# Graph attention in duos: the second duo's softmax spread over two slots, with a third buffer of masked scores

**Profile.** How to read it: one execution, slowest core, us unless ns; L and a number is a source line. 1 busy time by engine, 2 the same in 40 slices (tenths; PEclk the granted TensorE clock), 3 DMA queues, 4 the chain that set the end, 5 groups by cost and what they waited for, 6 DMA issues and landing times.

```text
span 1027.5 us, 25251 instructions
## 1 busy us (share of the span) xinstructions
PE 930.4 (91%) x8653; PEld 543.2 (53%) x8653; DVE 812.5 (79%) x1308; ACT 754.9 (73%) x2246; POOL 586.4 (57%) x557
## 2 busy tenths in 40 slices
PE   3888999999999999999999999999999999999986
PEld 1444555555555555555555555555555555555553
DVE  6888788887788887788787778887788888777874
ACT  4688876877876877877777867777876777876672
POOL 5476564566554567555567555566555576554361
PEclk9989999999999999999999999999999999999988
DMA  8376876776766766667676666666666667574556
GB/s 234 86 144 139 170 145 151 175 157 143 166 143 151 172 158 157 152 143 160 162 157 157 152 142 162 163 156 158 151 160 144 163 156 169 140 155 106 103 126 152
DMA packets 372999, 156.17 MB, mean 152 GB/s; under 512 B 322137, under 2 KB 372962, under 8 KB 372962
## 3 DMA queue, kind: packets, MB, share of 16 engines
q1 hardware_dynamic: 372944, 155.69, 66.9%
q10 hardware_dynamic: 18, 0.00, 0.0%
HBM read 54.99 MB, written 25.17 MB: 78 GB/s over the span
## 4 chain that ended last, share of the span: by engine, by line
issue 51%; POOL 26%; PE 7%; DVE 7%; ACT 5%; DMA 2%; POOLq 1%; SPq 0%; DVEq 0%; ACTq 0%
POOL h_parts L1099 8%; POOL s L1118 6%; POOL rstd L1080 3%; PE ps_qk L316 3%; POOL rstd L1073 3%; PE ps_m L316 3%; ACT s L582 2%; POOL x_res L1109 2%; DVE s L832 2%; POOL mask L1092 1%; POOL shift L1084 1%; DVE parts L878 1%; POOL shift L1076 1%; DMA w_raw_k<-in_L_gnn_Wk 1%; ACT parts L603 1%
## 5 line engine op out<-in xcount | busy, mean ns | idle before, releaser
L1118 POOL TENSOR_TENSOR s<-s,inv_sums 128x768 f32<-128x768 f32 x122 | 197.1, 1615 | 374.0 <-DVE inv_sums L823 374.0
L582 ACT ACTIVATE s<-s,neg_max 128x128 f32<-128x128 f32 x732 | 283.3, 391 | 10.0 <-DVE neg_max L841 10.0
L316 PE MATMUL ps_m<-w_hi_v,ht 128*128 128x384 f16 x768 | 197.7, 326 | 0.0
L316 PE MATMUL ps_qk<-ht,w_hi_q 128*128 128x512 f16 x576 | 173.6, 383 | 7.7 <-DVE w_lo_q L724 3.4
L316 PE MATMUL ps_qk<-ht,w_hi_k 128*128 128x512 f16 x576 | 172.2, 381 | 0.0
L878 DVE TENSOR_TENSOR parts<-s,parts 128x768 f16<-128x768 f32 x122 | 147.9, 1212 | 28.1 <-ACT parts L603 28.1
L593 ACT ACTIVATE ct_hi<-ps_s 128x768 f16<-128x768 f32 x59 | 47.9, 811 | 126.5 <-PE ps_s L372 126.5
L582 ACT ACTIVATION_READ_ACCUMULATOR s<-s,neg_max 128x1 f32 x732 | 139.8, 191 | 0.0
L1109 POOL TENSOR_TENSOR x_res<-x_res,out_bias 128x768 f32<-128x768 f32 x60 | 129.6, 2159 | 0.7 <-DMA x_res<-in_x 0.5
L316 PE MATMUL ps_m<-w_lo_v,ht 128*128 128x384 f16 x384 | 125.2, 326 | 0.0
L316 PE MATMUL ps_m<-w_hi_f,ct_hi 128*128 128x384 f16 x366 | 120.2, 328 | 2.8 <-DVE ct_lo L975 2.0
(11 more groups left out here) (134 smaller groups left out, 1902.5 us busy)
## 6 DMA issues: line engine op xcount, KB each, us to landing
x_in<-in_x SPq DMA_DIRECT2D x64, 384.0 KB, 3.3
x_res<-in_x SPq DMA_DIRECT2D x64, 384.0 KB, 3.7
out<-y SPq DMA_DIRECT2D x120, 192.0 KB, 2.1
adj_in<-in_adj SPq DMA_DIRECT2D x32, 64.0 KB, 2.7
pt<-parts SPq DMA_TRANSPOSE x128, 3.7
out<-x_res SPq DMA_DIRECT2D x8, 192.0 KB, 2.2
ht<-h_parts SPq DMA_TRANSPOSE x64, 4.6
w_raw_q<-in_L_gnn_Wq SPq DMA_DIRECT2D x1, 576.0 KB, 6.1
```

Source lines behind the costliest of these rows:

```text
L316: last = mm(psum, parts_a[a](i), parts_b[b](i), start=n == 0, stop=n == len(todo) - 1)
L582: last = activation(s[:, b, i, hd, :], s[:, b, i, hd, :], ACT.Exp, bias=neg_max[:, b, i, hd:hd + 1], accum_out=sums[:, b, i, hd:hd + 1])
L1118: nc.gpsimd.tensor_tensor(s[:, b, i, :, :], s[:, b, i, :, :], inv_sums[:, b, i, :].unsqueeze(2).to_broadcast([128, HEADS, NODES]), ALU.mul ...
```

**Starting point.**

- time, median of 3 runs: 1026.38 us (1025.8 to 1027.97)
- the profiled execution: 1029.32 us, span 1027.5 us, granted TensorE clock 0.973
- TensorE matmul (PE) busy: 930.4 us, 91%
- VectorE (DVE): 812.5 us, 79%
- ScalarE (ACT): 754.9 us, 73%
- GpSimd (POOL): 586.4 us, 57%
- DMA: 66.9% of 16 engines on the one queue of loads, stores and transposes

**Task.**

```python
x, adj                                   # (128, 128, 384) f32, (128, 128, 128) bool
h = jnp.maximum(_layernorm(x, axis=-1), 0.0)
q = _heads(h @ Wq + bq); k = _heads(h @ Wk + bk); v = _heads(h @ Wv + bv)
scores = jnp.einsum('bhqd,bhkd->bhqk', q, k) / np.sqrt(HEAD_SIZE)
bias = jnp.where(graph_mask, 0.0, NEG)[:, None]
probs = jax.nn.softmax(scores + bias, axis=-1)
ctx = jnp.einsum('bhqk,bhkd->bhqd', probs, v)
x = x + ctx.reshape(...) @ Wf + bf
```

**Modification.** The masked scores `s` get a third buffer: duos of even number use one, those of odd number take turns with the other two. The small softmax arrays get four buffers. With that the second duo (odd number) reaches into one slot more: its first exponentials stay in the even slot, its second exponentials open ScalarE's next odd slot, beside the scores and contexts, and its normalising, splitting and turning follow there. The first duo's second graph is split in the even slot. Loads of x and of the residual are issued by graph, two for one, and stand among the turns of the queue in another order. Arithmetic and matmuls are the same. The diff, cut to its core:

```diff
-        s = sb("s", [128, 2, 2, HEADS, NODES])
-        neg_max = sb("neg_max", [128, 2, 2, HEADS])
+        s = sb("s", [128, 3, 2, HEADS, NODES])
+        neg_max = sb("neg_max", [128, RING, 2, HEADS])
...
-        def turned_buffer(k):
+        def buffer(k):
             return 0 if k % 2 == 0 else 1 + k // 2
...
@@ SyncE: the queue of loads, turns and stores @@
                 def turn(i):
-                    u, b = t - 1, (k - 1) % 2
+                    u, b, ku = t - 2, k % 2, (k - 2) % RING
...
-                if not static or t != 1 - TURN:
-                    load_x()
-                load_residual()
-                turn_h()
-                for i in range(2):
-                    store(i)
-                    turn(i)
...
+                elif k % 2 == 0:
+                    load_x(0, parts_lo, 2 * (t - 2) + 1)
+                    turn(0)
+                    load_x(1, h_lo_ready, t + TURN + 1)
+                    load_residual(0, v_ps, 2 * t + 2)
+                    turn_h()
+                    load_residual(1, parts_lo, 2 * (t - 2) + 2)
+                    turn(1)
+                    for i in range(2):
+                        store(i, y_ready, 2 * (t - LATE) + 1 + i)
+                else:
+                    load_x(0, h_lo_ready, t + TURN + 1)
+                    load_residual(0, v_ps, 2 * t + 2)
+                    turn_h()
+                    store(0, y_ready, 2 * (t - LATE) + 1)
+                    turn(0)
+                    store(1, parts_lo, 2 * (t - 2) + 2)
+                    turn(1)
+                    load_x(1, h_lo_ready, t + TURN + 1)
+                    load_residual(1, v_ps, 2 * t + 2)
...
@@ ScalarE @@
+                last, older = (k - 1) % RING, (k - 2) % RING
                 if k % 2 == 1:
+                    exponentials(1, t - 2, older, 0)
+                    exponentials(1, t - 2, older, 1)
                     upper_context(0)
                     upper_context(1)
-                exponentials(0, 0)
-                qk_upper(0)
-                exponentials(0, 1)
-                v_upper(0)
-                v_upper(1)
-                exponentials(1, 0)
-                qk_upper(1)
-                exponentials(1, 1)
-                upper_probs(0)
-                if k % 2 == 1:
+                    upper_probs(0, t - 2, older)
+                    exponentials(0, t - 1, last, 0)
+                    qk_upper(0)
+                    exponentials(0, t - 1, last, 1)
+                    v_upper(0)
+                    v_upper(1)
+                    exponentials(1, t - 1, last, 0)
+                    qk_upper(1)
+                    exponentials(1, t - 1, last, 1)
+                    upper_probs(1, t - 2, older)
+                    upper_probs(0, t - 1, last)
                     norm(0)
                     qk_upper(2)
+                    norm(1)
+                    upper_h()
                 else:
+                    qk_upper(0)
+                    upper_probs(1, t - 2, older)
+                    v_upper(0)
+                    v_upper(1)
+                    exponentials(0, t - 1, last, 0)
+                    qk_upper(1)
+                    exponentials(0, t - 1, last, 1)
+                    norm(0)
                     qk_upper(2)
-                    norm(0)
-                upper_probs(1)
-                norm(1)
-                upper_h()
+                    norm(1)
+                    upper_h()
...
@@ VectorE @@
-                def masked_scores(i, u, b):
+                def masked_scores(i, u, ku):
...
-                    wait(dve, parts_lo, 2 * u - 3 + i)
+                    b = ku % 2
+                    wait(dve, parts_lo, (2 * u - 3 if b == 0 else 2 * u - 7) + i)
...
                 if k % 2 == 1:
-                    for i in range(2):
-                        masked_scores(i, t - 1, 0)
-                    for i in range(2):
-                        masked_scores(i, t, 1)
-                    maxima(0, t - 1, 0)
+                    masked_scores(0, t - 1, last)
+                    masked_scores(1, t - 1, last)
+                    masked_scores(0, t, k)
+                    reciprocals(1, t - 2, older)
+                    masked_scores(1, t, k)
+                    maxima(0, t - 1, last)
                     lower_context(0)
                     lower_context(1)
-                    maxima(1, t - 1, 0)
+                    maxima(1, t - 1, last)
+                    reciprocals(0, t - 1, last)
                     qk_lower(0)
-                    reciprocals(0)
                     lower_v(0)
                     lower_v(1)
+                    lower_probs(0, t - 2, older)
+                    residual(0)
+                    reciprocals(1, t - 1, last)
+                    qk_lower(1)
                     spread()
                     spread_done()
-                    residual(0)
+                    residual(1)
                     mean_and_variance()
-                    qk_lower(1)
-                    residual(1)
-                    reciprocals(1)
-                    lower_probs(0)
-                    maxima(0, t, 1)
+                    lower_probs(1, t - 2, older)
+                    lower_probs(0, t - 1, last)
                     qk_lower(2)
-                    lower_probs(1)
+                    maxima(0, t, k)
                 else:
-                    maxima(1, t - 1, 1)
                     qk_lower(0)
-                    reciprocals(0)
                     lower_v(0)
+                    lower_probs(1, t - 2, older)
                     lower_v(1)
                     spread()
+                    reciprocals(0, t - 1, last)
                     spread_done()
                     qk_lower(1)
                     mean_and_variance()
-                    reciprocals(1)
-                    lower_probs(0)
+                    maxima(1, t - 1, last)
                     qk_lower(2)
                     residual(0)
-                    lower_probs(1)
                     residual(1)
...
@@ GpSimd @@
-                biased_x()
                 if not static or t >= 0:
                     lower_h(t + TURN, (k + TURN) % 2)
-                normalised(0)
-                if k % 2 == 0:
+                biased_x()
+                last, older = (k - 1) % RING, (k - 2) % RING
+                if k % 2 == 1:
+                    normalised(1, t - 2, older)
+                    normalised(0, t - 1, last)
+                    normalised(1, t - 1, last)
+                else:
                     mask_of_group()
-                normalised(1)
+                    normalised(0, t - 1, last)
                 factors()
```

More of the change, by code:

```diff
@@ L199, in slot, with load_x, load_residual @@
                 static = isinstance(t, int)
-                def load_x():
-                    if not valid(t + LOAD):
-                        return
+                def load_x(i, semaphore, value):
                     u, r = t + LOAD, (k + LOAD) % RING
[L205 to L211, removed]
+                    if valid(u):
+                        wait(sp, semaphore, value)
+                        sp.dma_start(x_in[:, r, i, :], x_rows[:, bass.ds(2 * u + i, 1), :].rearrange("n g f -> n (g f)")
+                                     ).then_inc(x_loaded[r], 16)
+                def load_residual(i, semaphore, value):
                     u, r = t - 1, (k - 1) % RING
                     if valid(u):
-                        wait(sp, v_ps, 2 * t + 2)
-                        sp.dma_start(x_res[:, r, :, :], x_rows[:, bass.ds(2 * u, 2), :]).then_inc(xr_loaded[r], 16)
+                        wait(sp, semaphore, value)
+                        sp.dma_start(x_res[:, r, i, :], x_rows[:, bass.ds(2 * u + i, 1), :].rearrange("n g f -> n (g f)")
+                                     ).then_inc(xr_loaded[r], 16)
                 def turn_h():
@@ L224, in turn_h, with store @@
                                                h_parts[:, b, :, :].rearrange("p a n -> p (a n)")).then_inc(h_turned[b], 16)
-                def store(i):
+                def store(i, semaphore, value):
                     u = t - LATE
                     if valid(u):
-                        if k % 2 == 1:
-                            wait(sp, parts_lo, 2 * (t - 1) + 1 + i)
-                        else:
-                            wait(sp, y_ready, 2 * u + 1 + i)
+                        wait(sp, semaphore, value)
                         sp.dma_start(out_rows[:, bass.ds(2 * u + i, 1), :].rearrange("n g f -> n (g f)"), y[:, i, :]
@@ L240, in turn @@
                             wait(sp, parts_lo, 2 * u + 1 + i)
-                        sp.dma_start_transpose(pt[:, turned_buffer((k - 1) % RING), i, :, :],
-                                               parts[:, b, i, :, :].rearrange("p a n -> p (a n)")).then_inc(turned[b][i], 16)
-                if not static or t != 1 - TURN:
-                    load_x()
-                load_residual()
-                turn_h()
```

(89 more changed lines are left out.)

25 lines of the change are left out of this document (12 added, 13 removed).

**Estimate beforehand.** The prediction took TensorE to set the pace, with its waits at the even slot's end the time to win. Sum: 1026.4 less 63.3 us of waits plus about 21 us given back is 984 us, range 962 to 1014.

**After the run.** The edit saved 8.4% of the run time.

| | before | after |
|---|---|---|
| time, median | 1026.64 us (4 runs) | 941.3 us (939.24 to 942.01, 4 runs) |
| ratio | | 0.9164, 95% interval 0.9147 to 0.9182 |
| span of the profiled execution | 1027.5 us | 937.4 us |
| TensorE busy | 930.4 us (91%) | 898.2 us (96%) |
| TensorE idle (span less busy) | 97.1 us | 39.2 us |

The forecast was 984 us (962 to 1014). The direction was right, the gain twice as large: 85 us for 42.

What follows compares the result with a forecast made beforehand.

Steps and rivals of the forecast that it cites:

- the price of TensorE's waits: Between 200 and 900 us only TensorE's idle 48 us could be won; three waits over 30 to 980 us counted 63.3 us.
- what the odd slot would give back: Odd slot: work ahead of low parts of q, k and v returns about a third of 63.3 us as TensorE waits.
- The waits would go: End of even slot: TensorE's waits on y (36.4 us), low k (14.9 us) and masked scores (12.0 us) mostly covered.
- Earlier y: Even slot: low part of k and both y come some 1.5 to 2 us earlier, covering y's 1.3 us average wait.
- strongest way to the other side: Fuller odd slot: low v or late transposes cost TensorE over 2.1 us in some 30 pairs; near 1040 us; slower: 0.15.

**Why the prediction was wrong in size and right in direction.**

The forecast was 984 us, the kernel took 941.3 us. Two terms of its sum failed: the price of TensorE's waits, which left out the clock (some 26 us), and what the odd slot would give back (21 us, of which at most 9 came).

**The main cause.** Before, VectorE did two subtractions for the second duo's probabilities between the low part of k, the output rows y and the masking of the scores. TensorE waited for all three at the end of each even slot, 63.3 us in all from 30 to 980 us, and its clock fell to 0.50 behind these waits in about one pair of slots in three (11 times in that stretch). The change takes both subtractions out of that place. The profiled span fell by 90.1 us: 57.9 us of TensorE's idle time (97.1 to 39.2 us) and 32.2 us of its busy time (930.4 to 898.2 us) for the same 8653 matmuls. By the mean granted clock, 0.973 of 1027.5 us against 0.998 of 937.4 us, some 26 of the 32 us are the clock; the other 6 us stay open. What shows the cause is the changed kernel with waits put back: three added VectorE maxima ahead of y, some 2.8 us of work where the two subtractions had taken 2.78 us, made TensorE wait 1.71 and 0.44 us in one even slot, together as long as the 0.44, 1.26 and 0.44 us before the change. The clock came to 0.975 and the time to 1028.97 us, that of before (1028.29 us, timed beside it).

**The waits would go: right.** That these waits bound the kernel, and that they hung on VectorE's work in the even slot, held. Of the three waits 2.5 us are left after the change.

**About a third would be given back in the odd slot: wrong, by some 12 us or more.** The prediction took 21 us off the gain for new waits behind one more subtraction, a reciprocal and a copy ahead of the low parts of q, k and v. All of TensorE's idle time from 30 to 890 us after the change is 9.4 us (860 less 850.65). The prediction counted the work moved into the odd slot and did not set it against the room there: before, ScalarE stood idle for 4.47 us ahead of the contexts and VectorE for 1.55 us ahead of the odd slot's first y. It also misplaced the subtraction, which stands behind the low parts of the first q and of v, and VectorE still waits for TensorE at the y after it:

```profile
493.00 0.75 DVE L849 SCALAR_TENSOR_TENSOR q_lo<-ps_qk,qk_bias,q_hi 128x512 f16<-128x512 f32 x1
493.66 1.01 DVE L919 TENSOR_TENSOR v_lo<-ps_m,v_hi 128x384 f16<-128x384 f32 x2
494.59 0.95 DVE L912 TENSOR_TENSOR parts<-s,parts 128x768 f16<-128x768 f32 x1
496.83 0.62 DVE L838 SCALAR_TENSOR_TENSOR y<-ps_m,unscale,x_res 128x384 f32<-128x384 f32 x1 [1.29 <-PE ps_m L338]
```

The 1.29 us in brackets is idle time of VectorE that ended with a product of TensorE.

**The price of a wait: the term that was missing.** The prediction held that only TensorE's idle time could be won, and its sum took each wait at its face value. 1026.4 less 63.3 is 963 us, with every named wait gone; the kernel ran in 941.3 us, below even that, because the clock gave back some 26 us more. The page of before showed it: a granted clock of 0.973 over 1027.5 us is 27.7 us of lost clock, more than the 22 us between the forecast and its lower bound. The Trainium skill's page "TensorE: Matmul & The Clock Gate", section "A second HAM failure mode: psum-queue depth-cycling", tells of a kernel whose short idle stretches between groups of matmuls were enough to swing the clock. This trace agrees: behind waits of 0.44, 1.26 and 0.44 us the contexts at 501 us ran at 0.50.

**Not every wait costs clock.** With one and two added maxima TensorE was idle for 51.2 and 76.1 us and the clock stayed at 0.996 and 0.995; the step to three added 26.8 us of idle time and 18.9 us of busy time. With both subtractions moved into the odd slot of the kernel before, and two buffers, TensorE was idle for 92.5 us, nearly as long as before, at 0.993: there the waits stood before and behind the contexts and not together. And in the kernel before itself the next pair of slots had waits of 0.44, 1.26 and 0.42 us, and its contexts ran at 1.00. What exactly makes the clock fall these runs do not settle.

**Earlier y: half of the mechanism.** The prediction put first that both y come earlier. That alone is worth next to nothing: with only the second y put ahead of the subtraction, TensorE waited 10.4 us on y (before 36.4) but 71.3 us on the masked scores (before 12.0), and the kernel took 1118.35 us. Some 37 us of these waits (1.24 us in each of 30 slots, an estimate) came from the subtraction's new place beside a GpSimd operation, where it took 2.20 us for 0.96; without them the waits would have been a few us shorter than before. The whole stretch of VectorE's order up to the masking counts.

**What the other parts of the change are for.** Both subtractions moved into the odd slot with two buffers gave 1004.94 us; a subtraction then had to precede the masking of its own buffer, and TensorE waited 39.3 us for that masking. The third buffer took this wait to 1.7 us, but the time only to 994.99 us, since TensorE now waited 29.2 us for the turn of h, late in a queue whose stores waited for subtractions; the clock was back at 0.995, but TensorE idle for 80.6 us. This is the late transpose that the prediction named as its strongest way to the other side. In the change, which turns the probabilities a slot later in another order of the queue, TensorE waited 3.3 us for h. So of the 87 us from 1028.29 to 941.3 us, 33 us came with the subtractions moved and the third buffer; the last 54 us, between the queue's order, the loads by graph, the moved exponentials and GpSimd's order, these runs do not separate.

**What to carry to other kernels.**

Before costing a wait of TensorE, look at the granted clock behind it: here 58 us less of idle time came with 90 us less of span, and the mean clock of the page of before already showed some 28 us lost. When work is moved, set it against the idle time in the rows at its new place before charging for it, and follow the moving engine's order to the last thing that TensorE needs, not to the first. Work that is moved across a buffer's reuse or through an ordered DMA queue needs the buffer and the queue's order moved with it.

**What the runs showed of the hardware that was not expected.**

One more VectorE operation of 0.94 us in each of 31 even slots cost 17 us when it was the first (941.3 to 958.42 us), 27 us when it was the second (958.42 to 985.69 us) and 43 us when it was the third (985.69 to 1028.97 us); the clock fell from 0.995 to 0.975 with the third.

The same subtraction of 768 elements took 0.95 us in many rows, but 1.82 us or 2.20 us where a GpSimd operation with two inputs over 768 elements had started just before it; its mean was 1212 ns before, 957 ns after and 1481 ns in the kernel before with the second y written ahead of the subtraction. The Trainium skill's page "SBUF — State Buffer", section "SBUF: two separate sides", says that VectorE and GpSimd share a pair of ports, and that one of them blocks while the other holds it. The traces agree as far as they go: in that kernel the subtraction that began at 508.96 us lasted to 511.16 us, and GpSimd's addition, begun at 508.53 us, ended at 510.34 us. It went the other way too: before the change, where the subtraction began first (515.08 us, 0.91 us long), GpSimd's normalising begun at 515.24 us took 2.08 us, and 1.47 us at 494.90 us. Of the 2.78 us that the two subtractions took ahead of the masking before the change, some 0.87 us (1.82 less 0.95, an estimate) were such a collision.
